# A table of positions for each answer, block-diagonal keys for the first half, split table loads and another opening

## The edit

AT becomes one table for each answer (with a pair of offsets for `min` and `exp`, one for each half, a list of places for the table loads, and a step for each expert unit), and all of its numbers are new. Beside it:

```diff
-AT = [{'cut': 2.71, 'min': 0.19, ...   (one line: layer 0, layer 1, one-off places)
+AT = [{
+    "cut": 3.76,
...
+    "toep": (37.05, 38.85, 39.6, 41.45, 42.83, 45.1, 46.68, 48.6),
...
-        at = AT[layer_of(s)]
+        at = AT[s]
...
-        put(one["toep"][0] + one["toep"][1] * n, "toep", 0, n)
+        put(one["toep"][n], "toep", 0, n)
...
+    k_bd = sb("k_bd", [P, 2, 2, P], F32R)
...
+        sp.dma_start(mask_u8[:, 0], a["mask0"].partition_broadcast(P)).then_inc(loaded["mask0"], 16)
+        sp.dma_start(bias0[:], a["bias0"]).then_inc(loaded["bias0"], 16)
         sp.dma_start(x_sb[:, 2:4], x_tiles[:, 2:4]).then_inc(loaded["x1"], 16)
-        sp.dma_start(bias0[:], a["bias0"]).then_inc(loaded["bias0"], 16)
-        sp.dma_start(mask_u8[:, 0], a["mask0"].partition_broadcast(P)).then_inc(loaded["mask0"], 16)
...
             if kind == "ke":
                 w.wait_ge(*t_ring.filled("kt", s, n))
+                if n == 0:
+                    w.wait_ge(zeros, 1)
+                    if s > 0:
+                        w.wait_ge(s_done, len(SLOTS) * (s - 1) + 2)
+                    for j in range(2):
+                        rows = slice(j * DH, j * DH + DH)
+                        ins = act.activation(k_bd[rows, :, j],
+                                             t_ring.bank("kt", s, 0)[rows, 0:2 * P].rearrange("p (a k) -> p a k", a=2),
+                                             ACT.Copy)
+                    ins.then_inc(k_diagonal, 1)
...
+        dve.memset(k_bd[:].bitcast(F32), 0.0)
...
+                if half == 0:
+                    w.wait_ge(k_diagonal, s + 1)
+                    for i in range(steps):
+                        w.wait_ge(*q_emptied(s, 0, first + i))
+                        dst = s_bank[n % 2][i // 2][:, i % 2 * N:i % 2 * N + N]
+                        for k, (lhs, part) in enumerate(((qT_hi, 0), (qT_hi, 1), (qT_lo, 0))):
+                            ins = pe.matmul(dst, lhs[:, buf, first + i, 0:P],
+                                            k_bd[:, part].rearrange("p j k -> p (j k)"), start=(k == 0), stop=(k == 2))
...
-WARM_BEGIN = 10
+WARM_BEGIN = 8
...
-WARM_AHEAD = {item: n for item, n in ((("kv", 0, 0), 2), (("kt", 0, 0), 2), (("kvn", 0, 0), 2), (("S", 0, 0), 1),
+WARM_AHEAD = {item: n for item, n in ((("kv", 0, 0), 2), (("kt", 0, 0), 1), (("kvn", 0, 0), 1),
                                       (("xt", 1, 0), 2), (("kv", 1, 0), 2)) if ORDER.index(item) < FIRST_OUTPUT}
-FILL = {("W", 1, 1): 3, ("W", 3, 0): 3, ("T", 4, 0): 2, ("kv", 6, 0): 3, ("m_weights", 0, 0): 3, ("m_x", 0, 1): 2,
+FILL = {("W", 1, 0): 3, ("W", 2, 1): 3, ("T", 4, 0): 2, ("kv", 6, 0): 3, ("m_weights", 0, 0): 3, ("m_x", 0, 1): 2,
```

More of the change, by code:

```diff
@@ L144, in attention_order @@
                     put(last + here, kind, s, half)
-                proj = last + (one["W"] if s == LAST[0] else at["W"][half])
+                proj = last + at["W"][half]
             put(proj, "W", s, half)
@@ L179, in attention_order @@
     tiles = [(k, i) for k in range(len(UNITS)) for i in range(DOWN_TILES)]
-    for (k, i), here in zip(tiles, sorted(begins[k] + one["unit"] * i for k, i in tiles)):
+    for (k, i), here in zip(tiles, sorted(begins[k] + one["unit"][k] * i for k, i in tiles)):
         put(here, "m_gate", k, TILE_ORDER[i])
@@ L183, in attention_order @@
         put(here + 0.4, "m_hidden", k, TILE_ORDER[i])
-    for (k, i), here in zip(tiles, sorted(downs[k] + one["unit"] * i for k, i in tiles)):
+    for (k, i), here in zip(tiles, sorted(downs[k] + one["unit"][4 + k] * i for k, i in tiles)):
         if i == 0:
@@ L389, in _build @@
     ln_sb = sb("ln", [P, 2, D])
+    even = ln_sb[:, 0]
     sel = sb("sel", [P, EXPERT_TILES, P], F32R)
@@ L991, in _ @@
                 c = STEPS * s + n
-                keys = P * (half + 1)
                 p = prob_of(s, n)
@@ L1005, in _ @@
                 w.wait_ge(s_done, len(SLOTS) * s + slot + 1)
-                at = (n - SLOTS[slot][0]) * keys
+                i = n - SLOTS[slot][0]
                 for j in range(2):
@@ L1010, in _ @@
                         bias = nb[:, (PAIRS * s + n) % NB_SLOTS, j]
+                        scores = s_bank[slot % 2][i // 2][:, i % 2 * N + j * P:i % 2 * N + j * P + P]
                     else:
                         bias = (bias1 if lay == 0 else toep)[:, h]
-                    ins = dve.tensor_tensor_reduce(p[:, j], s_bank[slot % 2][j][:, at:at + keys],
-                                                   bias, -1.0, t0[:, buf, half, h:h + 1],
+                        scores = s_bank[slot % 2][j][:, i * N:i * N + N]
+                    ins = dve.tensor_tensor_reduce(p[:, j], scores, bias, -1.0, t0[:, buf, half, h:h + 1],
                                                    ALU.add, ALU.min, low[:, buf, half, h:h + 1])
@@ L1235, in _ @@
                     w.wait_ge(even_made, 1)
                     w.wait_ge(masks_made, lay + 1)
-                keys = P * (half + 1)
-                for i in range(steps):
-                    pair = first % PAIRS + i
-                    w.wait_ge(*q_emptied(s, half, pair))
-                    dst = [b[:, i * keys:i * keys + keys] for b in s_bank[n % 2]]
-                    if half == 1 and i == 0:
-                        for j in range(2):
-                            rows = slice(j * DH, j * DH + DH)
-                            pe.matmul(s_bank[n % 2][j][:].rearrange("p (t k) -> p t k", t=2), even_r[rows],
-                                      mask[lay][rows, s % B:s % B + 1].to_broadcast([DH, 2, N]), start=True, stop=False,
-                                      skip_group_check=True)
-                    for k, (lhs, part) in enumerate(((qT_hi, 0), (qT_hi, 1), (qT_lo, 0))):
-                        for j in range(2):
-                            rows = slice(j * DH, j * DH + DH)
-                            ins = pe.matmul(dst[j], lhs[rows, buf, pair, half * P:half * P + P],
-                                            kT[rows, buf, part, 0:keys], start=(half == 0 and k == 0), stop=(k == 2),
-                                            skip_group_check=(half == 1))
@@ new lines, in _ @@
+                    for j in range(2):
+                        rows = slice(j * DH, j * DH + DH)
+                        pe.matmul(s_bank[n % 2][j][:].rearrange("p (t k) -> p t k", t=2), even_r[rows],
+                                  mask[lay][rows, s % B:s % B + 1].to_broadcast([DH, 2, N]), start=True, stop=False,
+                                  skip_group_check=True)
+                    for i in range(steps):
+                        pair = first % PAIRS + i
+                        w.wait_ge(*q_emptied(s, 1, pair))
+                        for k, (lhs, part) in enumerate(((qT_hi, 0), (qT_hi, 1), (qT_lo, 0))):
+                            for j in range(2):
+                                rows = slice(j * DH, j * DH + DH)
+                                ins = pe.matmul(s_bank[n % 2][j][:, i * N:i * N + N], lhs[rows, buf, pair, P:N],
+                                                kT[rows, buf, part], start=False, stop=(k == 2), skip_group_check=True)
```

170 lines of the change are left out of this document (150 added, 20 removed).

## What the kernel has to compute

```python
xn  = layernorm(x, g_in)                       # 4 batch elements, 256 tokens, 128 features
q   = xn @ Wq                                  # 16 heads of 64
k,v = split(xn @ Wkv)                          # one key/value head, shared by all 16
k,v = concat(null_key, k), concat(null_value, v)
sim = q @ k.T + bias                           # 16 x 256 x 257; layer 1: q and k l2-normalised,
sim = where(causal & mask, sim, -max)          #   its bias is an MLP of the relative position
out = softmax(sim) @ v
x   = x + layernorm(out @ Wo, g_out)           # layers 0 and 1
x   = x + experts(x, cond)                     # layers 2 and 3: 8 experts, the best 2, and a shared one
```

## Where the time went without the edit

| | |
|---|---|
| median of 3 runs | 367.05 us |
| the profiled execution | 369.76 us, span 368.0 us |
| PE busy | 335.2 us, 91% of the span |
| DVE, ACT, POOL busy | 257.9 (70%), 242.6 (66%), 197.5 us (54%) |
| mean granted clock of PE | 0.986 |
| chain that ended last | PE 54%, DVE 13%, POOL 11%, ACT 9%, DMA 6%, issue 6% |

### One profiled run, no edit

How to read it: one execution, slowest core, us unless ns; L and a number is a source line. 1 busy time by engine, 2 the same in 40 slices (tenths; PEclk the granted TensorE clock), 3 DMA queues, 4 the chain that set the end, 5 groups by cost and what they waited for, 6 DMA issues and landing times.

```text
span 368.0 us, 7464 instructions
## 1 busy us (share of the span) xinstructions
PE 335.2 (91%) x2478; PEld 252.3 (69%) x2478; DVE 257.9 (70%) x916; ACT 242.6 (66%) x806; POOL 197.5 (54%) x282
## 2 busy tenths in 40 slices
PE   8869899997999896989998899989999899999996
PEld 7758576676677665766676577657677567686886
DVE  3656998997657577767778688678768617378662
ACT  2558777985788774867889688877985951232430
POOL 4590366488626954786779777966973232300000
PEclk9998999998999998999999999999999999999999
DMA  6852112330209950204620202020201200000001
GB/s 204 321 141 78 33 28 58 47 59 2 58 4 127 126 92 3 61 0 137 258 60 1 61 1 60 1 60 1 59 29 32 58 2 3 0 0 3 0 0 59
DMA packets 26655, 21.37 MB, mean 58 GB/s; under 512 B 2436, under 2 KB 25976, under 8 KB 26232
## 3 DMA queue, kind: packets, MB, share of 16 engines
q1 hardware_dynamic: 25624, 20.37, 22.6%
q10 hardware_dynamic: 992, 0.51, 1.1%
HBM read 19.84 MB, written 1.04 MB: 57 GB/s over the span
## 4 chain that ended last, share of the span: by engine, by line
PE 54%; DVE 13%; POOL 11%; ACT 9%; DMA 6%; issue 6%; SPq 0%; POOLq 0%; DVEq 0%
PE bank L1268 8%; PE bank L1251 6%; PE bank L1289 5%; PE bank L1260 5%; DVE sb_prob L1013 4%; POOL sb_nb L779 3%; DMA sb_r_rows<-recip_rows 3%; DMA recip_rows<-sb_zT 3%; ACT sb_pT L645 3%; ACT sb_prob L637 3%; PE bank L1211 3%; PE bank L1345 2%; PE bank L1383 2%; PE bank L1347 2%; PE bank L1346 2%
## 5 line engine op out<-in xcount | busy, mean ns | idle before, releaser
L637 ACT ACTIVATE sb_prob<-sb_prob,sb_low 128x128 f32<-128x128 f32 (+1 forms) x256 | 113.5, 449 | 10.4 <-DVE sb_low L1013 9.9
L645 ACT ACTIVATE sb_pT<-bank 128x512 f32<-128x512 f32 x96 | 54.9, 590 | 16.4 <-PE bank L1260 15.5
L1260 PE MATMUL bank<-sb_ident,sb_prob 128*128 128x128 f32 x384 | 58.1, 284 | 4.0 <-ACT sb_pT L645 2.0
L1260 PEld LDWEIGHTS bank<-sb_ident,sb_prob 128*128 128x128 f32 x384 | 43.1, 143 | 21.8 <-issue 10.9
L1268 PE MATMUL bank<-sb_pT,sb_v_a 128*64 128x512 f32 x192 | 48.3, 609 | 4.4 <-ACT sb_ln L658 2.2
L637 ACT ACTIVATION_READ_ACCUMULATOR sb_prob<-sb_prob,sb_low 128x1 f32 x256 | 49.6, 194 | 0.0
L1251 PE MATMUL bank<-sb_kT,sb_qT_hi 64*128 64x256 f32 (+1 forms) x512 | 47.6, 279 | 0.0
L784 POOL TENSOR_TENSOR sb_oT<-sb_oT,sb_r_rows 128x1024 f32<-128x1024 f32 x15 | 35.7, 2378 | 20.2 <-DMA sb_r_rows<-recip_rows 20.2
L1013 DVE CUSTOM_DVE_ANT_0 sb_prob<-bank,sb_nb,sb_t 128x128 f32<-128x128 f32 x128 | 38.4, 341 | 8.2 <-PE bank L1251 6.2
L1251 PEld LDWEIGHTS bank<-sb_kT,sb_qT_hi 64*128 64x128 f32 x512 | 41.5, 187 | 3.8 <-issue 1.3
L1289 PE MATMUL bank<-sb_wo,sb_oT 128*128 128x128 f32 x256 | 34.4, 291 | 5.7 <-POOL sb_oT L784 3.5
(11 more groups left out here) (199 smaller groups left out, 715.9 us busy)
## 6 DMA issues: line engine op xcount, KB each, us to landing
sb_r_rows<-recip_rows SPq DMA_DIRECT2D x30, 256.0 KB, 4.2
sb_packed<-in_packed SPq DMA_DIRECT2D x1, 2992.0 KB, 12.3
sb_bias<-in_bias SPq DMA_DIRECT2D x1, 2048.0 KB, 14.8
sb_toep<-bias_table SPq DMA_DIRECT2D x8, 256.0 KB, 12.8
sb_stage<-in_L_cond_Wq SPq DMA_DIRECT2D x2, 512.0 KB, 5.5
sb_bias<-in_bias SPq DMA_DIRECT2D x1, 1024.0 KB, 8.9
sb_wo<-in_L_cond_Wo SPq DMA_DIRECT2D x1, 512.0 KB, 13.4
sb_wo<-in_L_cond_Wout SPq DMA_DIRECT2D x1, 512.0 KB, 6.1
```

What stands on the lines that cost most here:

```text
L637: act.activation(p[:, j], p[:, j], ACT.Exp, scale=-1.0, bias=low[:, buf, half, h:h + 1], accum_out=total[:, buf, half, h:h + 1]).then_inc( ...
L645: act.activation(pT[:, c % PT_SLOTS].rearrange("p j q -> p (j q)"), t_ring.bank("T", s, n)[:], ACT.Copy).then_inc(t_ring.frees("T", s, n), 1)
L1260: ins = pe.transpose(dst[:, j * P:j * P + P], p[:, j % 2, kb * P:kb * P + P], ident[:])
```

## On the chip

The kernel now needs 2.8% less time.

The changed kernel takes 356.56 us (median of 4 runs, 356.16 to 358.62), the kernel before 367.01: the ratio is 0.972, with a 95% interval from 0.967 to 0.977. Ratios here leave out executions that are over 1.5% above the fastest of their kernel, and medians keep them. The forecast was 356.1. The sum came out; several of its terms did not, as the experiments show.

The account below looks back on a forecast made before the run. PE bounds the kernel, busy 335.2 of 368.0 us. Terms -4.4 - 3.5 - 3.6 - 2.0 + 0 + 1.5 + 1.0 = -11.0, scaled onto the 367.05 median, give 356.1 us; range 350.5 to 364.5.

Parts of the forecast that it names:

- The clock: PE's clock falls behind three waits: 1.7 us counted at W(2, 1), 1.7 at W(1, 0), 0.9 in the opening.
- Table loads, -4.4: Moving four of eight table loads earlier frees the reciprocals' store, removing W(2, 1)'s wait and clock fall: 4.4 us less.
- my list of signs of being wrong: Slot over 2 us, W(1, 1) wait over 1, new PE waits over 5 altogether, or clock newly under 0.9.
- O(1, 2) and the filling, -3.5: O(1, 2) ahead of weight_null on DVE, filling moved from W(1, 1) to W(1, 0): 3.5 us less.
- Opening, -3.6: Fewer spare matmuls and reordered transpose bring S(0, 1) 2.7 us sooner; with 0.9 of clock, 3.6 us less.
- Block-diagonal keys, 0 on PE and +1.5 on ACT: First-half score slots stay as long on PE; 16 extra ACT copies, 6.1 us, put a quarter on the path: +1.5.
- the lost overlap: First-half scores on 64 rows already overlap as two tiles, so the keys edit would cost 11.4 us; rival, 2%.
- Small waits -2.0: PE's waits at V for ACT get scores and Z in front; half of them counted, 2.0 us less.
- rest of the order +1.0: Items moved ahead of their inputs may create new waits: 1 us more, bounds 0 and +6.

Follow-up runs that it names:

- the last group: Third group of four kernels, run on one chip together with the kernel before (median 366.28 us there); it includes the changed kernel again, 356.71 us.
- eight loads in one run: Changed kernel with all eight table loads behind answer 2's first r_rows again: 359.56 us, ratio 0.985 to the kernel before.
- loads after r_rows, filling: Changed kernel with table loads waiting for r_rows to land and four spare matmuls ahead of answer 6's transpose: 356.92 us, ratio 0.973 to the kernel before.
- O(1, 2) behind: Changed kernel with weight_null ahead of O(1, 2) again and W(1, 0)'s filling back at W(1, 1): 359.09 us, ratio 0.979 to the kernel before.

## Review

### Why the prediction was right in sum, and where its steps failed

**The clock.** Right in size. In the last group, executions of the kernel before took 365.2 us at a mean clock of 0.995, 366.3 at 0.991, 368.7 at 0.986 and 369.9 at 0.981; its median clock was 0.991, and the changed kernel's was 1.00. So some 3 of the 10 us are falls of the clock that don't happen any more. I had counted 4.3 of them, but put them down to three waits. That mechanism is not borne out: the same wait for POOL at answer 6's transpose (2.3 to 2.4 us) is followed by a fall in four traces and not in three, the changed kernel's two among these.

**Table loads, -4.4.** The term was mis-sized, and its mechanism incomplete. "The whole 3.21 + 1.7 = 4.9 can go" was read from one execution; with the same loads the wait was 0.3 to 1.3 us in four other kernels. "The first four would end near 107, before the next store" held (that store took its 1.33). But r_rows ahead of them took 7.4 to 8.5 us in two traces, not the 6.08 that I allowed, and W(1, 1) and W(2, 0) together wait 2.2 us where I let 0.4 through; a wait at W(1, 1) over 1 us stands in my list of signs of being wrong, and one of the two traces has it. Undone in the new order, the split costs 3.0 us in the medians, but nothing between W(0, 1) and W(3, 0): W(2, 1) needs no split there, and no run ties the 3.0 us to the loads. Alone the split makes the kernel 2.6 us slower, since the loads wait for a mask conversion that the change moves as well.

**O(1, 2) and the filling, -3.5.** Right for the one wait: it is gone, and weight_null's last part takes 0.65 us. But from W(0, 1) to W(2, 0) the changed kernel takes as long as the one before (49.9 and 49.7 us), so other waits took what was won. Worth 1.9 us alone; undone it costs 2.4, by falls of the clock that stand elsewhere.

**Opening, -3.6.** Right in size: kv(1) came 2.55 us sooner, forecast 2.7, and W(0, 1) 4.3, with 1.7 of the clock in them. (The diff takes away two more spare matmuls than the prediction counts, one each at kt and kvn.) With the opening alone kv(1) came later than before, at 26.2 us, by the fall of the clock in that execution; with the 64-row scores in the changed kernel it came at 24.3 in spite of a fall.

**Block-diagonal keys, 0 on PE and +1.5 on ACT.** Slot and copies were sized right (1.43 to 1.48 us, 0.38 us each). The 1.5 for ACT does not show: the keys alone give 0.998, with an interval that holds 1. What I had not considered is the clock: without the keys, the mean clock was lower in the opening alone (0.983 on average against 0.990 with the keys) and in the changed kernel, which took 2.5 us longer at 0.976 to 0.99. Whether the form of the matmul does this, and how, is open. The 11.4 us that I had estimated from the Trainium skill ("TensorEngine Tiling (Array Packing)", Overview) for the lost overlap did not appear: 1.49 us before and 1.43 to 1.48 after.

**Small waits -2.0, rest of the order +1.0.** The step that failed most. Put back alone, the places of answers 2 to 7 cost 6.8 us. I had looked at the waits one by one and at no wait under a microsecond outside V; in the stretch from W(2, 0) to W(3, 0) the new places took away nearly all of PE's idle time.

So the sum is 0.5 us off in part by luck: the terms that were too large (loads, copy) and those that were too small (order, keys) offset each other. What undoing each part costs (3.0 + 2.5 + 2.4 + 6.8 = 14.7, without the opening) is more than the 10.4 us of the whole. These costs are no parts of a sum: all but the 6.8 lie wholly or mostly in falls of the clock, some of them ahead of the edit.

**Still open:** why the clock falls in some executions and not in others, for one in the opening of kernels whose opening is the changed kernel's to the instruction (eight loads in one run; loads after r_rows, filling; O(1, 2) behind). The traces show the same order on PE ahead of these falls, with waits that differ by some tenths of a microsecond. Also not told apart is which of the places carry the 3.5 us from W(2, 0) to W(3, 0), and how much of the rest of the 6.8 us is the clock's.

### What to carry to other kernels

Look at a wait in several executions, or in kernels that share it, before its length becomes a term: one trace gave 3.2 us for a wait that took 0.3 to 1.3 in four others. Compare kernels by where fixed points of the program start in their traces, and not by the waits alone: a wait that goes can come back before the next such point. Where PE's clock moves between executions, set the times beside the mean clocks, and do not put a fall down to an edit that stands behind it. Before a DMA is issued earlier, list all that it waits for, and whose transfer it will share the rings with.

### What the runs showed of the hardware

Scores on 64 rows and 128 columns gained nothing from standing in the two halves of the array: 24 take 1.49 us, about as long as 12 of 128 rows and 256 columns (1.43), while 12 of 64 rows and 256 columns take 0.71. The granted clock fell to the lower level in some executions of a kernel and not in others: over 15 to 28 us the traces of the new opening show 0.61 and 0.87 with 64-row scores, and 0.74 to 1.00 with the block-diagonal form. Four loads of 256 KB behind it took a load of r_rows from 4.2 us (median) to 8.5, and to 7.4 in a second trace. And the time of one kernel varies by 5 us between executions, in step with its mean granted clock: 365.2 at 0.995, 369.9 at 0.981.
